# Turning six gathered adjacency tiles by DMA transposes on ScalarE's queue instead of by TensorE

### Which function is being tuned?

```python
x = layernorm(x + L0(x, adj))      # (1e-8 * ones) @ normalised((A + A.T) / 2 + I) @ x
x = layernorm(x + L1(x, adj))      # edge attention, its factor times x
x = layernorm(x + L2(x, adj))      # (adj / s) @ quantised(relu(quantised(x) @ quantised(W)))
x = layernorm(x + L3(x, adj))      # relu(softmax(masked(scale * q @ k.T * adj)) @ v)
```

### Which lines change?

`turn_b` and its batches are gone from TensorE. ScalarE's `turned` issues one `dma_start_transpose` per slot, from `b_slots` straight into `bT`, in place of two copies from PSUM. It waits for the slot's gather and for the buffer to be free. Readers of `bT` wait for the DMA's own semaphore, which comes once for the whole slot and no longer for each half. The calls for slots 3 to 7 stand at other places of ScalarE's program than the copies did.

```diff
--- before.py
+++ after.py
@@ -396,12 +396,6 @@
 
         return B[:, k, t * P:(t + 1) * P] if t < OWN else bT[t % 3][:, k, :]
 
-    def turn_number(t, n):
-        return (t - OWN) * ROUNDS + n
-
-    def turn_bank(t, n):
-        return 3 if t < OWN + 2 else 6 + n
-
 
     z_bank = (4, 5)
     Z_BANK = (4, 5, 4)
@@ -695,16 +689,15 @@
                 part = slice(2 * half, 2 * half + 2)
                 act.activation((wq, wk, wv)[n][:, 0, part], raw3[:, part], ACT.Copy, scale=S64).then_inc(S("w3_high"), 1)
 
-            def turned(t, n):
-
-                act.wait_ge(S("bT_psum"), turn_number(t, n) + 1)
+            def turned(t):
+
+                act.wait_ge(S(gathered(t)), 16 if t < 4 else 64)
                 if t in (OWN + 1, OWN + 2):
                     act.wait_ge(S("p2_done"), T)
                 if t >= OWN + 3:
                     act.wait_ge(S("p3_done"), POS[t - 3] + 1)
                     act.wait_ge(S("rows_made"), rows_until(t - 3))
-                part = slice(T // ROUNDS * n, T // ROUNDS * (n + 1))
-                act.activation(bT[t % 3][:, part, :], mem.bank16(turn_bank(t, n)), ACT.Copy).then_inc(S("b_turned"), 1)
+                act.dma_start_transpose(bT[t % 3], b_slots[t - OWN]).then_inc(S(f"b_turned{t}"), 16)
 
             def x2_store(m):
                 act.wait_ge(S("x2_made"), m + 1)
@@ -718,7 +711,7 @@
                 if m >= 2:
                     qT_out(m - 2)
                 if m == T - 1:
-                    turned(2, 0)
+                    turned(2)
                 if m >= 2:
                     support(m - 2)
                 if m and FIRST_UNITS + m <= len(CHECK_UNITS):
@@ -727,16 +720,15 @@
                 if 2 <= m < T - 1:
                     v3_high(m - 2)
             qT_out(T - 2)
-            turned(2, 1)
             v3_high(T - 3)
             x2_store(T - 1)
+            turned(3)
+            turned(4)
             support(T - 2)
             qT_out(T - 1)
-            turned(3, 0)
             v3_high(T - 2)
             support(T - 1)
             v3_high(T - 1)
-            turned(3, 1)
 
             def x3_high(n):
                 act.wait_ge(S("x3_made"), n + 1)
@@ -762,22 +754,19 @@
                 act.wait_ge(S("exp"), g + 1)
                 act.activation(p_pair[i][:, 0, cols], part, ACT.Copy).then_inc(S("p_high"), 1)
 
-            turned(4, 0)
-            turned(4, 1)
+            turned(5)
             x3_high(0)
             weight_high(0, 0)
             weight_high(0, 1)
             xT_out(0)
+            turned(6)
             x3_high(1)
-            turned(5, 0)
-            turned(5, 1)
             xT_out(1)
             weight_high(1, 0)
+            turned(7)
             x3_high(2)
             weight_high(1, 1)
-            turned(6, 0)
             x3_high(3)
-            turned(6, 1)
             xT_out(2)
             x3_high(4)
             weight_high(2, 0)
@@ -785,8 +774,6 @@
             xT_out(4)
             x3_high(5)
             weight_high(2, 1)
-            turned(7, 0)
-            turned(7, 1)
             for n in range(K4):
                 high_of(q_pair, "q_sum", "q_high", n)
             act.activation(bv[:, 0, :], bv_raw, ACT.Copy, scale=S64).then_inc(S("w3_high"), 1)
@@ -1180,7 +1167,7 @@
                     for b in range(2):
                         dve.wait_ge(S(f"x2_stored{b}"), 16 * (T // 2))
                 if t >= OWN:
-                    dve.wait_ge(S("b_turned"), turn_number(t, 1))
+                    dve.wait_ge(S(f"b_turned{t}"), 16)
                 for i in range(OWN):
                     if t in LOCAL[i]:
                         at = LOCAL[i].index(t) * P
@@ -1618,23 +1605,6 @@
                 pe.wait_ge(S("ident_f"), 2)
                 pe.matmul(psum[0:CT, 3, 0:P], d_sel, ident_f2, start=True, stop=True).then_inc(S("d_sel_turned"), 1)
 
-            def turn_b(t, n):
-
-                pe.wait_ge(S(gathered(t)), 16 if t < 4 else 64)
-                if t == 2 and n == 0:
-                    pe.wait_ge(S("d_turned"), 1)
-                elif t < OWN + 2:
-                    pe.wait_ge(S("b_turned"), turn_number(t, n))
-                elif t == OWN + 2:
-                    pe.wait_ge(S("s_a"), T)
-                else:
-                    pe.wait_ge(S("b_turned"), turn_number(t - 1, n) + 1)
-                for k in range(T // ROUNDS):
-                    tile = T // ROUNDS * n + k
-                    last = pe.transpose(mem.bank16(turn_bank(t, n))[:, k, :], b_slots[t - OWN][:, tile * P:(tile + 1) * P],
-                                        ident[:])
-                last.then_inc(S("bT_psum"), 1)
-
             pe.wait_ge(S("wq8"), 1)
             for m in range(T):
                 ready = "v2_low" if m == 0 else None
@@ -1647,8 +1617,6 @@
                     d_slots(m - CHOICE_AT - 3)
                 if m == NODES_AT + 2:
                     d_turn()
-                if m == T - 1:
-                    turn_b(2, 0)
                 product(SECOND + m, m, v2, ready, SECOND_HALF, "p2_done")
                 if m >= 2:
                     support(m - 2)
@@ -1661,8 +1629,8 @@
                     name, value = bank_free(THIRD + n)
                     pe.wait_ge(S(name), value)
                 for k in tiles:
-                    if k % (T // ROUNDS) == 0 or k == tiles[0]:
-                        pe.wait_ge(S("b_turned"), turn_number(t, k // (T // ROUNDS)) + 1)
+                    if k == tiles[0]:
+                        pe.wait_ge(S(f"b_turned{t}"), 16)
                     if ready:
                         pe.wait_ge(S(ready), k + 1)
                     for h in range(2):
@@ -1690,21 +1658,16 @@
                 last.then_inc(S("p3_done"), 1)
 
             turn_q(T - 2)
-            turn_b(2, 1)
             third(2, range(4), "v3_low")
             support(T - 2)
-            turn_b(3, 0)
             third(2, range(4, 6), "v3_low")
             turn_q(T - 1)
             third(2, range(6, 8), "v3_low")
             support(T - 1)
-            turn_b(3, 1)
             third(2, range(8, T - 1), "v3_low")
             third(3, range(4))
             third(2, range(T - 1, T), "v3_low")
             third(3, range(4, 8))
-            turn_b(4, 0)
-            turn_b(4, 1)
             third(3, range(8, T))
 
             def turn_x(n):
@@ -1844,23 +1807,17 @@
 
             third(4, range(0, 12))
             turn_x(0)
-            turn_b(5, 0)
             third(4, range(12, 16))
-            turn_b(5, 1)
             turn_x(1)
             third_own(0)
             third_own(1)
             third(5, range(0, 8))
-            turn_b(6, 0)
             third(5, range(8, 16))
-            turn_b(6, 1)
             turn_x(2)
             third(6, range(0, 4))
             turn_x(3)
             third(6, range(4, 8))
             turn_x(4)
-            turn_b(7, 0)
-            turn_b(7, 1)
             q_own()
             third(6, range(8, 12))
             turn_x(5)
```

### What does the profiler show before the change?

How to read it: one execution, slowest core, us unless ns; L and a number is a source line. 1 busy time by engine, 2 the same in 40 slices (tenths; PEclk the granted TensorE clock), 3 DMA queues, 4 the chain that set the end, 5 groups by cost and what they waited for, 6 DMA issues and landing times.

```text
span 369.1 us, 5506 instructions; the slowest of 8 cores (360.6 to 369.1 us)
## 1 busy us (share of the span) xinstructions
PE 349.5 (95%) x2047; PEld 175.1 (47%) x2047; DVE 267.6 (72%) x557; ACT 167.7 (45%) x225; POOL 78.2 (21%) x147
## 2 busy tenths in 40 slices
PE   7789999999999999998889999999999799999894
PEld 6434444444444444443334455554545445775542
DVE  1587766569998758887679899977743868674884
ACT  2575666633232634555445445322453536623431
POOL 6243222210000022000001311134444623000101
PEclk9999999999999999999989999999999999999999
DMA  6999999990036485899997984128857723000001
GB/s 155 334 338 333 349 316 339 324 336 21 2 107 197 122 237 121 243 274 255 248 286 207 308 297 186 57 72 272 229 157 243 190 96 114 3 0 2 0 3 58
DMA packets 21439, 68.55 MB, mean 186 GB/s; under 512 B 2826, under 2 KB 3618, under 8 KB 19108
## 3 DMA queue, kind: packets, MB, share of 16 engines
q1 hardware_dynamic: 17140, 57.71, 50.8%
q0 software_dynamic: 1824, 6.29, 6.0%
q10 hardware_dynamic: 2448, 4.20, 3.1%
HBM read 50.87 MB, written 17.32 MB: 185 GB/s over the span
## 4 chain that ended last, share of the span: by engine, by line
PE 69%; DMA 11%; issue 6%; DVE 6%; ACT 5%; POOL 2%; SPq 1%; ACTq 0%; DVEq 0%; POOLq 0%
PE psum L1544 36%; PE psum L1525 12%; DMA arena<-in_adj 9%; PE psum L1491 4%; PE psum L1669 4%; PE psum L1577 3%; DMA big<-in_W_k 2%; PE psum L1728 1%; PE psum L1740 1%; PE psum L1779 1%; POOL small L595 1%; ACT arena L656 1%; PE psum L1919 1%; ACT arena L654 1%; PE psum L1817 1%
## 5 line engine op out<-in xcount | busy, mean ns | idle before, releaser
L1544 PE MATMUL psum<-big 128*128 128x512 f16 x728 | 163.7, 382 | 0.0
L1544 PEld LDWEIGHTS psum<-big 128*128 128x128 f16 x728 | 70.9, 99 | 83.3 <-issue 2.4
L1525 PE MATMUL psum<-big 128*128 128x512 f16 x196 | 44.7, 379 | 1.0 <-DVE big L865 1.0
L552 POOL TENSOR_SCALAR small<-small 128x1 f32<-128x1 f32 x16 | 7.6, 473 | 117.4 <-DVE small L1000 117.3
L1525 PEld LDWEIGHTS psum<-big 128*128 128x128 f16 x196 | 18.5, 98 | 25.7 <-DVE big L865 4.6
L1669 PE MATMUL psum<-big 128*128 128x512 f16 x128 | 29.3, 379 | 0.0
L865 DVE SCALAR_TENSOR_TENSOR big<-arena,small,big 128x512 f16<-128x512 f32 x16 | 12.0, 752 | 21.3 <-ACT big L641 21.3
L647 ACT ACTIVATE big<-arena,small 128x512 f16<-128x512 f32 x16 | 11.4, 719 | 35.1 <-DVE arena L885 28.3
L687 ACT ACTIVATE arena<-psum,small 128x512 f32<-128x512 f32 x15 | 10.3, 688 | 36.2 <-PE psum L1577 36.2
L654 ACT ACTIVATE arena<-arena,small 128x2048 f32<-128x2048 f32 (+15 forms) x16 | 19.1, 1194 | 10.2 <-DVE arena L952 10.1
L641 ACT ACTIVATE big<-arena,small 128x512 f16<-128x512 f32 x16 | 11.6, 722 | 23.6 <-POOL small L534 23.6
(11 more groups left out here) (302 smaller groups left out, 526.4 us busy)
## 6 DMA issues: line engine op xcount, KB each, us to landing
arena<-in_adj SPq DMA_DIRECT2D x12, 1024.0 KB, 12.2
b_scratch<-big SPq DMA_DIRECT2D x16, 512.0 KB, 10.3
arena<-in_x SPq DMA_DIRECT2D x16, 256.0 KB, 12.5
big<-in_adj SPq DMA_DIRECT2D x4, 1024.0 KB, 12.1
x_scratch<-arena ACTq DMA_DIRECT2D x16, 256.0 KB, 5.4
v_scratch<-big SPq DMA_DIRECT2D x16, 256.0 KB
arena<-in_adj SPq DMA_DIRECT2D x3, 512.0 KB, 7.7
arena<-row_scratch SPq DMA_DIRECT2D x1, 1024.0 KB, 15.3
```

The source lines that it names most:

```text
L1525: last = pe.matmul(psum[:, j, :], B[:, k, j * P:(j + 1) * P], v1[:, k, h, :], start=(k == 0 and h == 0), stop=(k == T - 1 and h == 1), ski ...
L1544: last = pe.matmul(psum[:, bank(s), :], B[:, k, i * P:(i + 1) * P], v[:, k, h, :], start=(k == first and h == 0), stop=(k == T - 1 and h = ...
```

### What were the times without the change?

| what | value |
|---|---|
| median of 3 runs | 373.2 us (372.42 to 373.75) |
| span of the profiled execution | 369.1 us |
| busy TensorE / VectorE / ScalarE / GpSimd | 349.5 / 267.6 / 167.7 / 78.2 us |
| 96 transposes of the gathered slots on TensorE | 259.6 to 313.2 us of the span |
| their 12 copies on ScalarE | about 1.02 us each |
| granted TensorE clock, slowest core | 0.994 |

### Did it help?

Change in run time: +5.8%.

The changed kernel took 395.0 us (median of 5 runs, 390.6 to 396.8) against 373.2 us; the ratio is 1.058, with a 95% interval of 1.051 to 1.065. The profiled execution took 390.6 us; its slowest core is core 5, with a span of 388.8 us (before: core 1, 369.1 us). Some executions fall into a slower state of the chip; medians here take all executions, ratios only those outside that state.

What follows compares the result with a forecast made beforehand. The prediction took TensorE to set the pace where the change acts. From 373.2 us it took off 3.1 us for seven batches and added 6 us of transpose latency, giving about 376 us, range 369.5 to 388.

Steps and rivals of the forecast that it cites:

- What bounds the kernel there: Second into third stage: TensorE sets the pace without a gap; twelve transpose batches of 0.44 us go, 5.3 us.
- seven of the twelve: First three and last four transpose batches counted as reaching the end, 3.1 us; the wait for gathered values limits the rest.
- Landing time of the first transpose: Ahead of the third stage: 8 to 10 us to land against 3.7 us allowed, so TensorE waits about 5 us.
- other traffic: Beside the first transpose: small pieces beside other transfers raise landing to 8 to 10 us, from 5.5 (load) and 7.4 (gather).
- The last three slots: Last three transposes: over 10 us each between issue and use, so they should be hidden.
- a far worse case: Issuing one transpose holds ScalarE's queue for several microseconds, delaying the copies of the last support tiles; no price given.
- The first uses of slots 3 and 4: Next two transposes, issued after the store at 267.26: needed near 273.5 and 278 plus the stall; one more microsecond may be lost.
- The way to a gain: Transposes land in about 5.5 us, issues well under 1 us, first stall under 2 us: 371.5 us; chance of faster 0.3.

### Why the prediction had the direction and missed the size

The forecast was 376 us, 3 us above the kernel before; the changed kernel took 395.0 us, 22 us above it. It became slower for the reason given, TensorE's wait for the first transpose, and for others that the sum left out. The main cause has two halves of equal size. TensorE waits 11.6 us in the mean for the first transpose, which lands in 16.0 us and not in 8 to 10. And the last three transposes, which were to cost nothing, hold ScalarE's queue and delay the load of W_k: they alone made the kernel 3.2% slower.

**What bounds the kernel there: right.** The forecast said that TensorE sets the pace. It runs without a gap from the second stage into the third, and the twelve batches of transposes, 0.44 us each, were 5.3 us of it. They left its timeline as foretold. The forecast counted seven of the twelve, 3.1 us, as reaching the end, because a later wait for gathered values would take back the others. No run shows that share: on the slowest core that wait (0.35 us before) was gone behind the longer ones.

**Landing time of the first transpose, the term that failed.** The forecast was 8 to 10 us, from a 512 KB load that took 5.5 us and a gather that took 7.4, and so a wait of about 5 us. On the chip a transpose of one slot, 2080 packets of 252 bytes, landed in 4.3 us when nearly alone, and in 12.6 to 22.2 us (mean 16.0) where the first one stands, beside gathers, stores and a load. TensorE waited 8.2 to 17.8 us for it, 11.6 in the mean. With 1 MB of gathers moved from beside it, the same transpose landed in 8.1 us in the mean, and TensorE's wait for it fell to 3.7 us. When those gathers were moved beside the next two transposes, and SyncE issued them all, TensorE waited 13.0 us for slot 3 instead and the kernel stayed 5.6% slower. So the main cause of this half is shown: a transfer in a stretch where the DMA engines are busy (mean share 0.72 before the change), with TensorE needing it within 4 us. That its small packets make it more sensitive than a plain transfer is not shown; no run changed them. The forecast added a little for "other traffic"; the traffic was the larger part of the landing.

**The last three slots were to be hidden, and cost as much as the first three.** The forecast gave them no time, with over 10 us each between issue and use. With slots 2 to 4 back on TensorE the kernel was still 3.2% slower, and with slots 5 to 7 back on TensorE it was 3.2% slower too. The slack was there, and the data did come in time (TensorE never waited for these slots); what the sum left out is what a transpose does to others. Issuing one held its queue for 1.4 to 2 us at best and mostly 3 to 8 us in a crowd, in front of ScalarE work that VectorE and TensorE wait for: 7.6 us of wait on the slowest core. And the load of W_k took 8.0 to 16.0 us instead of 6.5 to 7.9. With all issues on SyncE that wait was nearly gone and the loss fell from 5.8% to 2.9%; of this the shorter wait for the first transpose, 8.8 us instead of 11.6, is a part. With slot 6 issued behind the first use of W_k, and slots 2 to 4 on TensorE, the loss was 2.1% (1.3 to 2.8) instead of 3.2% (2.5 to 3.9).

**The held queue was named, as a far worse case with no price.** The forecast said that issuing a transpose might hold ScalarE's queue for several microseconds, and left it out of the sum. It said that the last support tiles would be delayed. In the changed kernel ScalarE stood still for 12.2 us there, but the hold lay hidden behind TensorE's wait for slot 2: the queue was free at 279.94 us, and the product whose result ScalarE takes next ended at 280.39. It showed when that wait was shortened: with slot 2 issued 8 us sooner TensorE waited 2.8 us for the slot and 6.7 us for ScalarE's copies. The three waits of this stage, for slot 2, for ScalarE behind the issues of slots 3 and 4, and for slot 3, lie one behind the other, and each edit that took one uncovered the next.

**TensorE's clock was missing from the sum.** After each long wait the products ran at the lower level of 1.2 GHz (granted clock 0.50 from 275 to 279 us): eight took 3.57 us instead of 1.89, and the q product 6.91 instead of 5.42. That is 7 us of the 23.7 us of added time on the slowest core, or about two fifths on top of the waits.

**The first uses of slots 3 and 4** were read at about 273.5 and 278 us. By the trace before, with the batches ahead of them gone, they would be near 272.7 and 280.1 us (estimates from 274.49 less four batches and 282.7 less six). In the changed kernel it made no difference, as neither slot was waited for.

**The way to a gain** was a landing of 5.5 us with an issue of well under 1 us. The landing exists, 4.3 us, but only with the DMA engines nearly free, and no issue was under 1 us: the shortest of all runs was 1.4.

The Trainium skill says, in "Advanced Engine Details and Errata", section "X-Bar Transpose (TRN2)", that on this chip transposing DMAs are as fast as regular ones. The runs agree for a transpose that is nearly alone (4.3 us for 512 KB, beside 5.5 us for the plain load of that size), and don't for one in a crowd (on the slowest core the first took 13.5 us, where two gathers of the same size took 9.9 us in the median and a plain load 4.2). In "DMA: Bandwidth & Descriptors", section "Issuing engines are not separate DMA queues", it says that transfers run on the same 16 engines and interleave whoever starts them, and that another issuing engine only saves the time of the issue, usually small. The first half agrees: issued from SyncE, the first transpose still took 14.4 us to land. The second doesn't for these transposes: an issue took 2.0 us beside a landing of 4.3, six held ScalarE's queue for 28 us in all, and moving them to SyncE gave back about half of the loss.

What stays open: why two thirds of the loss of the last three slots remained when slot 6 was issued later, beyond the 3.5 us for which two issues in a row still held ScalarE's work; how the stretch of a packet from 21 to 51 ns divides between the gathers, the stores, the loads and other transposes; and how the loss of the last three slots divides between the held queue and the late W_k, which no run took apart. No run had the stage free of all other transfers.

### What carries over to other kernels?

Price a DMA that replaces work of a compute engine with the other traffic of its own stretch, read from the DMA row of the profile there, and not with the landing of a plain load: here the same transfer took 4.3 us or 16. Give a DMA transpose three prices: its landing at the place of its first use, the hold of the queue that issues it with what stands behind it in that program, and the delay of the loads that share the engines. 5 us of TensorE were saved, off a TensorE that waited under 3 us in that stage, for transfers that made it wait and then run at half the clock.

### What did the hardware show that was not expected?

- Issuing one DMA transpose of 128 x 2048 fp16 held the queue of ScalarE for 1.4 to 2.1 us at best, and that of either engine mostly for 3 to 8 us and at most for 14.6 us when the DMA engines were busy, two in a row for 21.7 us. A plain store's issue takes 0.33 us.
- The landing of one and the same kind of transpose spread from 4.2 to 22.2 us within one execution of the program.
- Plain transfers beside them were stretched too: W_k (1 MB) from 7.4 to 16.0 us in the chain of waits of the slowest cores.
